# Stacked queries copied on the chip instead of through a scratch, with the first bias read moved ahead of the stacked keys

## The chip, the cores and the metric

The kernel runs on all 8 cores of one Trainium2 chip, as one program. Core c works on batch c // 2 and one half of its 512 tokens (256 query rows). Nothing is exchanged between cores. The metric is the device time of one execution in microseconds (us), that of the slowest core; the median over runs is compared.

## What is computed

One decoder layer with a layer norm behind each part: self-attention with a relative position term (16 heads of 16), cross-attention to 1024 context tokens (16 heads of 64, rotated keys), and a mixture of 8 experts with a shared one. The change touches only the self-attention and the start of the cross-attention's keys. Cut to that:

```python
Q = (q @ Wq + bq).reshape(b, s, h, d).transpose(0, 2, 1, 3)      # h = 16, d = 16
K = (q @ Wk + bk).reshape(b, s, h, d).transpose(0, 2, 1, 3)
V = (q @ Wv + bv).reshape(b, s, h, d).transpose(0, 2, 1, 3)
scores = jnp.einsum('bhid,bhjd->bhij', Q, K) / jnp.sqrt(d)
rel_idx = jnp.clip(pos[None, :] - pos[:, None] + MAX_REL, 0, 2 * MAX_REL)
scores = scores + jnp.einsum('bhid,ijd->bhij', Q, rel_table[rel_idx])
attn = jax.nn.softmax(scores, axis=-1)
ctx = jnp.einsum('bhij,bhjd->bhid', attn, V)
# cross-attention: keys, values = layer_norm(context) @ Wkv, keys rotated by cos and sin
```

## The kernel before

Each engine runs a list of instructions written out by hand, in order; semaphores tie the engines together. An instruction that waits holds up all that stands behind it on its engine. What matters here is the order of these lists from the start to the first steps of the self-attention loop.

**Projections.** TensorE (PE) computes the queries (line 634), the keys (641) and the values of the self-attention (`values_self(0)` and `values_self(1)`, 650). ACT writes the high parts of queries and keys (`q_hl`, `k_hl`, lines 1046 and 1049), DVE the remainders (`query_rest`, `key_rest`, 1285 and 1280).

**Stacking.** A score is one product over 96 rows: three stacked pieces of 32 rows (`STACK` 3, `HP` 32). `qst` holds the queries by pairs of heads, with the rows of the other head of a pair at zero. POOL clears it (499). The queries go to a DRAM scratch (419) and come back as six transfers (428). `kst` is filled by twelve transfers (448) of 128 KB, three for each group j of head pairs.

**Context.** The context arrives in four transfers (415). DVE takes its statistics (`context_stats`, 1294; `layer_norm_stats`, 137 to 143), ACT a logarithm and an exponential, DVE the inverse roots and the shift (149 to 151, 1306). Then for each quarter i of the context ACT normalises (`normalise_context(i)`, 1064), PE turns (`turn_context(i)`, 664), DVE applies the gains (`gain_context(i)`, 1327), ACT rounds the high part (`high_context(i)`, 1068) and DVE or POOL takes the low part (`low_context(i)`, 390). The weights are split alike (ACT 1060, POOL 504, DVE 1312). PE then makes pieces of cross-attention keys (`keys(i)`, 697, twelve matmuls) and values (`values(i)`, 711, six matmuls).

**Self-attention.** For every unit n (a head and one half of the query rows, 32 units) PE makes `relative(n)` (725), ACT copies it to `r_sb` (1121), and for each pair mm of units SP writes it to DRAM (`relative_out(mm)`, 439) and reads it back with a skewed stride as the bias (459). `scores(n)` (PE, 732) and the bias are joined on DVE (`biased(n)`, 1363), ACT takes the exponential (1127), PE turns the probabilities (`turn`, 744) and weighs the values (758). PE may make `relative(n)` only when ACT has copied n units (`r_done`). PE makes `relative(0)` to `relative(6)`, `scores(0)`, `keys(0)`, `keys(1)` and `values(0)` to `values(3)` ahead of the loop. In step n of the loop PE makes `relative(n + 8)` (in step 0 `relative(7)` and `relative(8)`), `scores(n + 1)`, the pieces that `STEPS` names, and from step 3 on `turn(n - 3)`. ACT's list runs one step behind.

`high_key(0)` (ACT, 1106) is the first write into a place that `k_hl` and `q_hl` share with the cross-attention's keys. So it waits until all of `kst` is filled. It stands in ACT's list behind the copies of `relative(7)` and `relative(8)` and the exponential of unit 0, and ahead of the copy of `relative(9)`.

Of the kernel before, what the change touches and what calls it, by code (L numbers as in the profile page):

```python
# [11 lines left out]

# [147 lines left out]
def decoder_layer(nc, io, out, ctx):  # L160
    def scratch(name, shape):
        return nc.dram_tensor(f"scratch_{name}", shape, F32, kind="Internal").ap()

    scr_q = scratch("q", (2, D, NQ))
# [8 lines left out]
    PREP_Q, PREP_K, PREP_V, C_BANKS = (0, 4), (1, 2), (3, 1), (7, 0, 3, 4)  # L173
# [19 lines left out]
    eps = m.sb("eps", [P, 1])  # L193
    x_work = m.sb("x_work", [P, 5, 2 * QT])
# [67 lines left out]
    ident_done, q_zero, consts, o_clear, tails_zero, moe_zero, eps_done = m.sems(  # L262
        "ident_done q_zero consts o_clear tails_zero moe_zero eps_done")

    k_mm, q_mm, v_mm, k_hi, k_lo, q_hi, q_lo, v_done, qscr_out, k_in, q_in = m.sems(
        "k_mm q_mm v_mm k_hi k_lo q_hi q_lo v_done qscr_out k_in q_in")
# [29 lines left out]
    def plan(**pieces):  # L296

        steps = {}
        for what, places in pieces.items():
            for i, at in places.items():  # L300
                for step, chunk in zip(at, CHUNKS[-len(at):]):
# [4 lines left out]
                 values={4: (2, 3), 5: (6, 7), 6: (10, 11), 7: (14, 15), 8: (21, 22), 9: (23, 24), 10: (25, 26), 11: (29, 30),  # L306
# [4 lines left out]
    FIRST_PIECES = [("keys", 0), ("values", 0), ("keys", 1), ("values", 1), ("values", 2), ("values", 3)]  # L311
# [81 lines left out]

    def down_bank(k, t):

        return UP_BANKS[(k + 1) % 2][0] if k == NK - 1 and t else DOWN_BANKS[k % 2]
# [11 lines left out]
    def _(sp):  # L408
# [8 lines left out]
        for c in range(KC):  # L417
            sp.wait_ge(q_lo, c + 1)
            sp.dma_start(scr_q[:, c * P:(c + 1) * P, :].rearrange("t p n -> p t n"), q_hl[:, :, c, :].bitcast(F32)).then_inc(qscr_out, 16)
        for kv_ in range(2):  # L420
            sp.dma_start(stage_0[:, kv_], io["xWkv"][0, kv_]).then_inc(w_in[0][kv_], 16)
        sp.wait_ge(qscr_out, 16 * KC)
        sp.wait_ge(q_zero, 1)
        for r, part_q in enumerate(PARTS_Q):
            for a in range(2):
                r0 = r * HP + a * DH
                src = scr_q[part_q].rearrange("(pr a d) n -> a d pr n", a=2, d=DH)[a]
                sp.dma_start(qst[r0:r0 + DH, :, a, :].bitcast(F32), src).then_inc(q_in, 16)
# [13 lines left out]
        sp.wait_ge(k_lo, KC)  # L442
        for r, part_k in enumerate(PARTS_K):
            if r == STACK - 1:
                relative_out(0)
            for j in range(P // HP):
                dst = kst[r * HP:(r + 1) * HP].rearrange("x (c j) n -> x j c n", j=P // HP)[:, j]
                sp.dma_start(dst.bitcast(F32), k_hl[j * HP:(j + 1) * HP, part_k].bitcast(F32)).then_inc(k_in, 16)
        for mm in range(NM):
            if mm and mm + 1 < NM:  # L450
                relative_out(mm + 1)
# [8 lines left out]
            if mm == 0:  # L460
                relative_out(1)
            if mm in (1, 2, 3, 4):

                kv_, c = (1, 1, 0, 0)[mm - 1], (mm - 1) % 2
                sp.wait_ge(clo_done, CT // 2)
                sp.dma_start(stage_1[:, kv_, c], io["xWkv"][1, kv_, :, c]).then_inc(w_in[1][kv_], 16)
            if mm == 5:
                sp.dma_start(x_and_biases[:, 0:QT * D], io["x_and_biases"][:, 0:QT * D]).then_inc(xo_in, 16)
            if mm == 6:
# [24 lines left out]
    def _(pool):  # L494
# [4 lines left out]
        pool.memset(qst[:].bitcast(F32), 0.0).then_inc(q_zero, 1)  # L499
# [8 lines left out]
        pool.wait_ge(q_zero, 1)  # L508
# [23 lines left out]
        spread_trig(0)  # L532
        split_keys_weights(0)
        pool.wait_ge(wlok_done, 1)
        spread_trig(1)
# [10 lines left out]
        def low_key(i):  # L546

            _, _, _, k_hi, k_lo = kk(i)
            if i == 0:

                pool.wait_ge(k_in, 16 * STACK * (P // HP))
                pool.wait_ge(qscr_out, 16 * KC)
# [8 lines left out]
        low_context(pool, 1)  # L561
        keys(0)
        low_context(pool, 2)
# [59 lines left out]
    def _(pe):  # L623
# [43 lines left out]
        pe.wait_ge(wv_in, 16)  # L667
        values_self(0)
        pe.wait_ge(ident_done, 2)
        turn_context(0)  # L670
        values_self(1)
        turn_context(1)

# [45 lines left out]
        def relative(n):  # L719
# [4 lines left out]
            pe.wait_ge(r_done, n)  # L724
            pe.matmul(ps[:, MISC, 0:n_cols - first], qst[0:ROWS, h // 2, h % 2, qt * P:(qt + 1) * P], rel_x[0:ROWS, first:n_cols],  # L725
                      start=True, stop=True).then_inc(r_mm, 1)

        def scores(n):
            qt, h = divmod(n, H)
            if n >= 2:  # L730
                pe.wait_ge(ttr_done, n - 1)
            pe.matmul(ps[:, S_BANKS[n % 2], :], qst[0:ROWS, h // 2, h % 2, qt * P:(qt + 1) * P], kst[0:ROWS, h // 2, :],  # L732
# [51 lines left out]


        keys(0)
        turn_context(2)
        pe.wait_ge(q_in, 16 * 2 * STACK)
        pe.wait_ge(rel_done, 1)
        pe.wait_ge(k_lo, KC)  # L790
        relative(0)
        values(0, (0,))
        relative(1)
        values(0, (1,))
        turn_context(3)
        relative(2)
        keys(1)
        relative(3)
        values(1)
        relative(4)  # L800
        values(2)
        relative(5)
        values(3)
        relative(6)
        pe.wait_ge(k_in, 16 * STACK * (P // HP))
        scores(0)
        for n in range(SELF_STEPS):
# [3 lines left out]
            if n + 1 < N:  # L811
# [223 lines left out]
    def _(act):  # L1035
        act.dma_start(w_self[:, 0], io["Wq"]).then_inc(wq_in, 16)
        act.dma_start(w_self[:, 1], io["Wk"]).then_inc(wk_in, 16)
        act.dma_start(w_self[:, 2], io["Wv"]).then_inc(wv_in, 16)
# [605 lines left out]
```

## Time and profile before

| | us |
|---|---|
| median of 3 runs | 244.88 |
| lowest and highest | 244.31, 247.21 |
| profiled execution | 244.61 |
| its span on the slowest core (core 3) | 242.8 |
| spans of the 8 cores | 236.1 to 242.8 |

The span runs from the first to the last instruction of a core; some 1.8 us of the profiled execution's time lie around it. Times in the rows are us from the start of the span of the core named, and core 3 where none is named. A row of a timeline gives start, duration, engine, line and operation; in square brackets stands how long the engine had been idle before and what released it. PEclk is TensorE's granted clock in tenths of full speed.

### The profile page before, as it was taken

The numbers are of one execution on the slowest core, as the hardware profiler recorded it, in microseconds if no ns is written. First come the engines' busy times: TensorE is split into PE (matmuls) and PEld (weight loads), VectorE is DVE, ScalarE is ACT, GpSimd is POOL, SyncE is SP. The second block draws the span as 40 slices with busy tenths as digits, with TensorE's granted clock in tenths as the row PEclk, the third lists the DMA queues.
The fourth block names the chain that finished last, engine by engine and source line by source line (L and its number), as shares of the span: only waits on it lengthen the run. The fifth ranks groups of instructions, "written<-read, shape, count | busy, mean of one in ns | idle before, by whom it ended". The sixth has DMA issues, their size and how long they took to land.

```text
span 242.8 us, 6231 instructions; the slowest of 8 cores (236.1 to 242.8 us)
## 1 busy us (share of the span) xinstructions
PE 216.2 (89%) x2472; PEld 167.2 (69%) x2472; DVE 158.4 (65%) x300; ACT 125.2 (52%) x237; POOL 94.5 (39%) x106
## 2 busy tenths in 40 slices
PE   6862996999999899999989999999899999989980
PEld 6532784878888677877877777676666775857850
DVE  3266791557797776731659957897665487657874
ACT  2116744688889795445326455655245443013771
POOL 6065982334436860421088725069300000000550
PEclk9997798599999999999999999999999999999997
DMA  5999755878857765130000001307996000000001
GB/s 130 230 335 189 154 146 182 255 205 271 236 191 206 235 198 99 24 151 0 0 3 3 3 3 27 151 0 96 181 196 142 3 3 3 0 0 0 3 0 43
DMA packets 16508, 26.08 MB, mean 107 GB/s; under 512 B 1696, under 2 KB 12704, under 8 KB 16192
## 3 DMA queue, kind: packets, MB, share of 16 engines
q1 hardware_dynamic: 14272, 21.75, 31.7%
q0 software_dynamic: 1488, 2.88, 7.7%
q10 hardware_dynamic: 720, 1.05, 1.8%
q8 instruction: 20, 0.33, 0.6%
q14 instruction: 8, 0.07, 0.1%
HBM read 20.43 MB, written 6.55 MB: 111 GB/s over the span
## 4 chain that ended last, share of the span: by engine, by line
PE 72%; DVE 9%; DMA 7%; issue 4%; ACT 3%; POOL 2%; SPq 1%; DVEq 0%; ACTq 0%; POOLq 0%
PE ps L893 12%; PE ps L876 10%; PE ps L697 9%; PE ps L711 8%; PE ps L744 6%; DMA ctx_in<-in_ctx 5%; PE ps L758 3%; PE ps L923 3%; PE ps L732 3%; PE ps L907 3%; PE ps L847 2%; PE ps L725 2%; DMA scratch_r<-r_sb 2%; PE ps L977 1%; PE ps L782 1%
## 5 line engine op out<-in xcount | busy, mean ns | idle before, releaser
L1225 ACT ACTIVATE probs<-ps 128x1024 f32<-128x1024 f32 x32 | 31.1, 1023 | 29.1 <-PE ps L876 29.1
L1482 DVE TENSOR_SCALAR probs<-probs 128x1024 f32<-128x1024 f32 x32 | 25.2, 794 | 17.1 <-ACT probs L1225 17.1
L543 POOL TENSOR_TENSOR key<-rot_a,rot_b 128x256 f32<-128x256 f32 x16 | 13.9, 867 | 56.9 <-DVE rot_b L1346 56.8
L402 POOL TENSOR_TENSOR result<-result,part 128x512 f32<-128x512 f32 x6 | 7.0, 1160 | 55.7 <-ACT part L1259 55.7
L1363 DVE CUSTOM_DVE_ANT_0 sc<-ps,bias 128x512 f32<-128x512 f32 x32 | 21.6, 683 | 10.1 <-DMA bias<-scratch_r 5.8
L558 POOL TENSOR_TENSOR k_l<-key,k_h 128x512 fp32r<-128x512 f32 x16 | 22.4, 1397 | 13.6 <-ACT k_h L1106 13.6
L876 PE MATMUL ps<-q,k_h 32*128 32x256 f32 x512 | 25.0, 290 | 0.3 <-DVE q L1447 0.3
L1127 ACT ACTIVATE probs<-sc,neg_max 128x512 f32<-128x512 f32 x32 | 23.3, 727 | 2.7 <-PE ps L744 2.1
L876 PEld LDWEIGHTS ps<-q,k_h 32*128 32x128 f32 x512 | 18.8, 185 | 5.7 <-issue 5.0
L1371 DVE COPY probs_t<-ps 128x512 f32<-128x512 f32 x21 | 14.5, 691 | 12.5 <-PE ps L744 12.4
L1488 DVE TENSOR_TENSOR pairs<-probs 128x1024 f32<-128x1024 f32 x16 | 21.4, 1338 | 0.6
L697 PE MATMUL ps<-c_hi,w_hi 128*128 128x256 f32 x64 | 20.0, 313 | 0.7 <-DVE rot_b L1346 0.7
L744 PE MATMUL ps<-ident,probs 128*128 128x128 f32 x128 | 19.4, 274 | 0.9 <-DVE probs_t L1371 0.7
L1121 ACT COPY r_sb<-ps 128x256 f32<-128x256 f32 (+1 forms) x32 | 13.7, 428 | 10.9 <-PE ps L725 7.3
L697 PE MATMUL ps<-c_lo,w_hi 128*128 128x256 f32 x64 | 18.6, 290 | 0.0
L697 PE MATMUL ps<-c_hi,w_lo 128*128 128x256 f32 x64 | 18.5, 290 | 0.0
L744 PEld LDWEIGHTS ps<-ident,probs 128*128 128x128 f32 x128 | 14.7, 140 | 5.3 <-issue 4.3
L711 PE MATMUL ps<-w_hi,c_hi 128*128 128x512 f32 x32 | 14.0, 437 | 1.9 <-issue 1.9
L893 PE MATMUL ps<-probs,val 128*32 128x256 f32 x256 | 15.5, 382 | 0.0
L697 PEld LDWEIGHTS ps<-c_hi,w_hi 128*128 128x128 f32 x64 | 12.6, 197 | 3.2 <-issue 3.0
L725 PE MATMUL ps<-rel_x,qst 96*128 96x256 f32 (+1 forms) x32 | 12.7, 397 | 2.3 <-ACT r_sb L1121 2.2
L1345 DVE TENSOR_TENSOR rot_a<-ps,trig 128x512 f32<-128x512 f32 x16 | 11.0, 685 | 5.1 <-POOL key L544 2.7
(189 smaller groups left out, 501.7 us busy)
## 6 DMA issues: line engine op xcount, KB each, us to landing
scratch_r<-r_sb SPq DMA_DIRECT2D x12, 384.0 KB, 3.6
bias<-scratch_r SPq DMA_DIRECT2D x8, 384.0 KB, 4.5
bias<-scratch_r SPq DMA_DIRECT2D x8, 256.0 KB, 4.8
kst<-k_hl SPq DMA_DIRECT2D x12, 128.0 KB, 3.5
moe_up<-in_upT POOLq DMA_DIRECT2D x4, 352.0 KB, 10.0
ctx_in<-in_ctx SPq DMA_DIRECT2D x4, 256.0 KB, 11.1
stage<-in_xWkv SPq DMA_DIRECT2D x2, 512.0 KB, 8.2
stage<-in_xWkv SPq DMA_DIRECT2D x4, 256.0 KB, 5.7
```

The lines of the kernel that those rows point to most:

```text
L558: pool.tensor_tensor(k_lo, key[:, i % 2], k_hi.bitcast(F32), ALU.subtract).then_inc(klo_done, 1)
L697: mm = pe.matmul(ps[:, keys_bank(i), part * QUARTER:(part + 1) * QUARTER], w[:, 0, c, cols], a[:, tokens, c, :], start=(c == n == part == ...
L711: mm = pe.matmul(ps[:, values_bank(i), :], a[:, t, c, :], w[:, 1, c, :], start=(c == n == 0), stop=(c == KC - 1 and n == 2))
L725: pe.matmul(ps[:, MISC, 0:n_cols - first], qst[0:ROWS, h // 2, h % 2, qt * P:(qt + 1) * P], rel_x[0:ROWS, first:n_cols], start=True, stop= ...
L744: mm = pe.transpose(ps[:, PT_BANK, s * P:(s + 1) * P], probs_1[:, u % P1_RING, s * P:(s + 1) * P], ident[:])
L876: mm = pe.matmul(ps[:, h, kk_ * NQ:(kk_ + 1) * NQ], k_part[mine, 2 * g + part, t * P:(t + 1) * P], q2[mine, p % 2, part_q, part, :], start ...
L893: mm = pe.matmul(ps[h * XR:(h + 1) * XR, XO_BANK, part * NQ:(part + 1) * NQ], value_place(half, 2 * j + kk_)[:, o:o + XR], probs_2[:, (2 * ...
L1127: act.activation(probs_1[:, n % P1_RING, :], sc[:, n % SC_RING, :], ACT.Exp, scale=-1.0, bias=neg_max[:, n:n + 1], accum_out=den[:, n:n + ...
L1225: act.activation(probs_2[:, b % PROBS], ps[:, 2 * a:2 * a + 2, :], ACT.Exp, scale=XD ** -0.5).then_inc(exp2_done, 1)
L1363: dve.tensor_tensor_reduce(sc[:, n % SC_RING, :], ps[:, S_BANKS[n % 2], :], bias[:, mm % 3, n % 2, :], -DH ** -0.5, BIG, ALU.add, ALU.min, ...
L1482: dve.tensor_scalar(probs_2[:, b % PROBS], probs_2[:, b % PROBS], CLIP_HI, CLIP_LO, ALU.min, ALU.max).then_inc(clip_done, 1)
L1488: dve.tensor_tensor(pairs[:, d % 2], both[:, :, 0], both[:, :, 1], ALU.add).then_inc(add2_done, 1)
```

## The change

`qst` is no longer filled through DRAM. ACT and DVE write it with 24 copies of 32 rows and 512 elements (`stacked_queries`): ACT 12 with a per-row scale, DVE 12 as a multiplication with a per-row scalar. The scale is a column of ones and zeros (`head_rows`, ten small memsets on DVE), which makes the zero rows; POOL's clearing of `qst` is dropped. ACT's transfer of the relative table is issued third instead of fifth. `relative(0)` to `relative(3)` and `values_self(1)` stand ahead of the context's first turn on PE. SP reads bias 0 ahead of the stacked keys, and fills these group by group (`stacked_keys(j)`), each with a semaphore of its own, groups 2 and 3 inside the loop over mm. `values(2)` and `values(3)` move into the loop of steps. Four later transfers of weights and two of inputs are issued two turns of mm later.

Banks and the plan of the loop:

```diff
-    PREP_Q, PREP_K, PREP_V, C_BANKS = (0, 4), (1, 2), (3, 1), (7, 0, 3, 4)
+    PREP_Q, PREP_K, PREP_V, C_BANKS = (0, 4), (1, 5), (3, 6), (7, 0, 3, 4)
...
-                 values={4: (2, 3), 5: (6, 7), 6: (10, 11), 7: (14, 15), 8: (21, 22), 9: (23, 24), 10: (25, 26), 11: (29, 30),
+                 values={2: (0, 1), 3: (2, 3), 4: (3, 4), 5: (6, 7), 6: (10, 11), 7: (14, 15), 8: (21, 22), 9: (23, 24), 10: (25, 26), 11: (29, 30),
...
-    FIRST_PIECES = [("keys", 0), ("values", 0), ("keys", 1), ("values", 1), ("values", 2), ("values", 3)]
+    FIRST_PIECES = [("keys", 0), ("values", 0), ("keys", 1), ("values", 1)]
...
+    def stacked_queries(r, j, a):
+
+        return (qst[r * HP:(r + 1) * HP].rearrange("x (c j) a n -> x j a c n", j=P // HP)[:, j, a],
+                q_hl[j * HP:(j + 1) * HP, PARTS_Q[r]].bitcast(F32), head_rows[j * HP:(j + 1) * HP, a:a + 1])
```

SP's list (the two writes of the scratch and the six reads into `qst` go too):

```diff
+        sp.dma_start(stage_0[:, 0], io["xWkv"][0, 0]).then_inc(w_in[0][0], 16)
...
+        relative_out(0)
+        sp.dma_start(stage_0[:, 1], io["xWkv"][0, 1]).then_inc(w_in[0][1], 16)
+        bias_in(0)
+        sp.wait_ge(k_lo, KC)
+        stacked_keys(0)
+        relative_out(1)
+        stacked_keys(1)
+        for mm in range(1, NM):
+            if mm + 1 < NM:
+                relative_out(mm + 1)
+            bias_in(mm)
+            if mm < 3:
+                stacked_keys(1 + mm)
```

POOL's list:

```diff
-        pool.memset(qst[:].bitcast(F32), 0.0).then_inc(q_zero, 1)
...
         spread_trig(0)
+        spread_trig(1)
         split_keys_weights(0)
-        pool.wait_ge(wlok_done, 1)
-        spread_trig(1)
```

PE's list up to the loop:

```diff
+        values_self(0)
+        pe.wait_ge(ident_done, 2)
+        relative(0)
+        values_self(1)
+        relative(1)
+        relative(2)
+        relative(3)
+        turn_context(0)
+        turn_context(1)
+        pe.wait_ge(k_lo, KC)
         keys(0)
+        relative(4)
         turn_context(2)
...
+        relative(5)
+        scores(0)
+        pe.wait_ge(v_done, 2)
+        values(0)
+        relative(6)
         turn_context(3)
...
+        scores(1)
         keys(1)
...
         values(1)
```

ACT's list, ahead of the loop. Between `high_stacked(2, 0)` and `relative(2)` stand the logarithm and the exponential of the context's variance. `high_key(0)` now waits for the four semaphores of the stacked keys and for both kinds of stacked queries:

```diff
+        def high_stacked(j, r):
+            for a in range(2):
+                dst, src, rows_ = stacked_queries(r, j, a)
+                act.activation(dst, src, ACT.Identity, scale=rows_).then_inc(q_act, 1)
+
+        high_stacked(0, 0)
+        high_stacked(0, 1)
...
         high_keys(0)
+        high_stacked(1, 0)
+        high_keys(1)
+        high_stacked(1, 1)
+        relative(0)
+        relative(1)
+        high_stacked(2, 0)
...
+        relative(2)
+        relative(3)
         act.wait_ge(crs_done, 1)
         normalise_context(0)
         split_weights(0, 0)
         normalise_context(1)
         high_context(0)
         split_weights(0, 1)
+        high_stacked(2, 1)
+        high_context(1)
+        relative(4)
         normalise_context(2)
+        relative(5)
+        relative(6)
         normalise_context(3)
...
-                act.wait_ge(k_in, 16 * STACK * (P // HP))
-                act.wait_ge(qscr_out, 16 * KC)
+                for stacked_in in k_in:
+                    act.wait_ge(stacked_in, 16 * STACK)
```

DVE's list, ahead of the loop. Behind the first part come the layer norm's statistics, then `key_rest(1)`, then the roots and the shift:

```diff
+        low_stacked(0)
+        low_stacked(1)
+        context_stats(0)
+        low_stacked(2)
+        low_stacked(3)
+        context_stats(1)
+        key_rest(0)
+        context_stats(2)
+        context_stats(3)
...
+        values_self(0)
+        high_stacked(0)
         gain_context(0)
-        values_self(0)
+        values_self(1)
         low_context(dve, 0)
         gain_context(1)
         split_values_weights(0)
+        high_stacked(1)
...
+        gain_context(2)
+        rotate(0)
+        biased(0)
+        gain_context(3)
+        biased(1)
+        rotate(1)
```

## Rows read from the trace of the kernel before

**Rows 1.** The page: busy time by engine, and the 40 slices of the span.
```profile
PE 216.2 (89%) x2472; PEld 167.2 (69%) x2472; DVE 158.4 (65%) x300; ACT 125.2 (52%) x237; POOL 94.5 (39%) x106
...
PE   6862996999999899999989999999899999989980
...
PEclk9997798599999999999999999999999999999997
```

**Rows 2.** Transposes of probabilities (line 744), window 0 to 60: core 3, core 6.
```profile
L744 PE MATMUL ps<-ident,probs x24: 270/272/300, 49.5 to 59.2; 128*128 128x128 f32 x24
...
L744 PE MATMUL ps<-ident,probs x36: 271/273/302, 44.9 to 59.3; 128*128 128x128 f32 x36
```

**Rows 3.** Timeline of PE, 14 to 50 us.
```profile
14.01 1.89 PE L650 MATMUL ps<-w_self,xT 128*128 128x256 f32 x8
22.65 1.09 PE L664 MATMUL ps<-ident,ctx_in 128*128 128x128 f32 x4 [6.75 <-ACT ctx_in L1064]
23.53 3.62 PE L650 MATMUL ps<-w_self,xT 128*128 128x256 f32 x8
27.62 0.36 PE L697 MATMUL ps<-c_hi,w_hi 128*128 128x256 f32 x1
...
41.55 0.58 PE L725 MATMUL ps<-rel_x,qst 96*128 96x256 f32 x1 [2.16 <-ACT r_sb L1121]
...
46.25 0.41 PE L725 MATMUL ps<-rel_x,qst 96*128 96x256 f32 x1
...
48.30 0.38 PE L725 MATMUL ps<-rel_x,qst 96*128 96x256 f32 x1
```

**Rows 4.** Timeline of ACT, 12 to 45 us.
```profile
12.50 0.69 ACT L1049 ACTIVATE k_hl<-ps,vectors 128x512 fp32r<-128x512 f32 x1 [1.24 <-PE ps L641]
...
21.42 1.09 ACT L1064 ACTIVATE ctx_in<-ctx_in,c_shift,c_rstd 128x256 f32<-128x256 f32 x2 [1.40 <-DVE c_shift L1306]
...
42.24 0.37 ACT L1121 COPY r_sb<-ps 128x256 f32<-128x256 f32 x1 [0.75 <-PE ps L725]
...
44.35 0.60 ACT L1106 CAST k_h<-key 128x512 fp32r<-128x512 f32 x1
```

**Rows 5.** DVE multiplications with per-row scalars, SBUF to SBUF, and POOL's trig copies.
```profile
L1400 DVE TENSOR_SCALAR lat<-x_res,x_moments,x_rstd x2: 405/410/414, 119.1 to 119.4; 128x256 f32<-128x256 f32 x2
...
L1482 DVE TENSOR_SCALAR probs<-probs x32: 629/695/1231, 128.1 to 202.7; 128x1024 f32<-128x1024 f32 x32
...
L527 POOL COPY trig<-trig x6: 1032/1038/1377, 17.9 to 28.6; 32x1024 f32<-32x1024 f32 x6
```

**Rows 6.** Timeline of DVE, 11 to 40 us.
```profile
11.29 0.48 DVE L1285 SCALAR_TENSOR_TENSOR q_hl<-ps,vectors,q_hl 128x256 fp32r<-128x256 f32 x1 [0.97 <-ACT q_hl L1046]
...
16.20 0.75 DVE L1294 BATCH_NORM_STATS2 c_stats<-ctx_in 128x6 f32<-128x256 f32 x2 [0.71 <-DMA ctx_in<-in_ctx]
...
17.97 0.99 DVE L143 SCALAR_TENSOR_TENSOR c_var<-c_work 128x8 f32<-128x8 f32 x1
18.88 0.74 DVE L1280 SCALAR_TENSOR_TENSOR k_hl<-ps,vectors,k_hl 128x512 fp32r<-128x512 f32 x1
...
20.09 0.17 DVE L150 SCALAR_TENSOR_TENSOR c_work<-c_work,c_var 128x8 f32<-128x8 f32 x1
...
25.46 1.04 DVE L390 TENSOR_TENSOR c_lo<-ctx_in,c_hi 128x512 fp32r<-128x512 f32 x1
...
40.03 0.69 DVE L1363 CUSTOM_DVE_ANT_0 sc<-ps,bias 128x512 f32<-128x512 f32 x1 [3.44 <-DMA bias<-scratch_r]
```

**Rows 7.** The chain of waits: start, duration, what; one piece of keys, one of values.
```profile
33.07 1.44 PE ps L697 x12
...
34.63 1.41 PE ps L711 x6
```

**Rows 8.** Line 448 (stacked keys): duration of an issue, and time to landing.
```profile
L448 SPq DMA_DIRECT2D kst<-k_hl x12: 585/588/752, 22.1 to 34.6; - x12
...
DMA to landing us min/median/max: 2.8/3.5/3.9
```

More of the change, by code:

```diff
@@ L11 @@
 from contextlib import ExitStack
+from itertools import product
 import numpy as np
@@ L439, in relative_out, with stacked_keys, bias_in @@
             sp.dma_start(dst, r_sb[:, mm % 2, :, first:last]).then_inc(r_out[mm % 2], 16)
[L442 to L446, printed above, removed]
+        def stacked_keys(j):
+            for r, part_k in enumerate(PARTS_K):
                 dst = kst[r * HP:(r + 1) * HP].rearrange("x (c j) n -> x j c n", j=P // HP)[:, j]
[L448 to L451, printed above, removed]
+                sp.dma_start(dst.bitcast(F32), k_hl[j * HP:(j + 1) * HP, part_k].bitcast(F32)).then_inc(k_in[j], 16)
+        def bias_in(mm):
             sp.wait_ge(r_out[mm % 2], 16 * (mm // 2 + 1))
@@ L1049, in high_keys, with relative @@
             act.activation(k_hl[:, 0, c, :], ps[:, PREP_K[c], :], ACT.Identity, bias=bias_qk[:, 1, c:c + 1]).then_inc(k_hi, 1)
-        high_keys(0)
+        def relative(n):
+            first, n_cols, at = self_r(n)
+            mm = n // 2
+            if mm >= 2:
+                act.wait_ge(r_out[mm % 2], 16 * (mm // 2))
+            act.wait_ge(tails_zero, 1)
+            act.wait_ge(r_mm, n + 1)
+            act.copy(r_sb[:, mm % 2, n % 2, at:at + n_cols - first], ps[:, MISC, 0:n_cols - first]).then_inc(r_done, 1)
+        high_keys(0)
+        high_stacked(1, 0)
[4 more added lines that the diff above has]
+        high_stacked(2, 0)
         act.wait_ge(cvar_done, 1)
@@ L1098, in high_key @@
             if i == 0:
[L1100 to L1101 removed]
+                for stacked_in in k_in:
+                    act.wait_ge(stacked_in, 16 * STACK)
+                act.wait_ge(q_act, 12)
+                act.wait_ge(q_dve, 12)
                 act.wait_ge(v_mm, 2)
@@ L1288, in _ @@
         dve.memset(eps[:], EPS).then_inc(eps_done, 1)
+        for a in range(2):
+            dve.memset(head_rows[:, a:a + 1], float(a)).then_inc(rows_done, 1)
+        dve.wait_ge(rows_done, 2)
+        for j, a in product(range(P // HP), range(2)):
+            dve.memset(head_rows[j * HP:j * HP + DH, a:a + 1], 1.0 - a).then_inc(rows_done, 1)
         dve.memset(r_sb[:, :, :, RDATA:].rearrange("p s h w -> p (s h) w"), 0.0).then_inc(tails_zero, 1)
@@ L1298, in _, with low_stacked @@
         query_rest(1)
-        for i in range(CT // 2):
-            context_stats(i)
+        dve.wait_ge(rows_done, 10)
+        dve.wait_ge(q_lo, KC)
+        def low_stacked(j):
+            for a in range(2):
+                dst, src, rows_ = stacked_queries(2, j, a)
+                dve.tensor_scalar(dst, src, rows_, None, ALU.mult).then_inc(q_dve, 1)
+        low_stacked(0)
[7 more added lines that the diff above has]
+        context_stats(3)
         dve.wait_ge(c_st, CT)
         layer_norm_stats(dve, link, c_stats, CT, c_mean[:], c_var[:], c_work, cvar_done)
-        key_rest(0)
+        key_rest(1)
         dve.wait_ge(croot_done, 1)
@@ L1328, in gain_context, with high_stacked @@
                                   ALU.mult, ALU.add).then_inc(ct_done, 1)
+        def high_stacked(r):
+            for a in range(2):
+                dst, src, rows_ = stacked_queries(r, P // HP - 1, a)
+                dve.tensor_scalar(dst, src, rows_, None, ALU.mult).then_inc(q_dve, 1)
+        values_self(0)
+        high_stacked(0)
         gain_context(0)
-        values_self(0)
+        values_self(1)
         low_context(dve, 0)
```

114 lines of the change are left out of this document (36 added, 78 removed).

## The prediction

> **What bounds the kernel now.** I read the busy shares first, then the slices, then one mark in each core, then the timelines up to that mark. TensorE is busy 89% of the span, and from the eighth slice on its digits are nearly all 9 [rows 1]. Only at the start are there holes, and there too its clock is below full: 7, 7, 8 and 5 tenths in slices 4, 5, 7 and 8. So what counts is when TensorE reaches its full list. As a mark I take the first transpose of probabilities, `turn(0)` in step 3. It starts at 49.5 on core 3 and 44.9 on core 6 [rows 2]; from the mark to the end are 242.8 - 49.5 = 193.3 and 236.1 - 44.9 = 191.2 us. Behind the mark the cores differ by 2 us, ahead of it by 4.6. A change of the start therefore goes through to the end, almost us for us.
>
> Ahead of the mark core 3 has two wide holes: 6.75 us before the first turn of the context at 22.65, and 2.16 us before `relative(7)` at 41.55 [rows 3]. Behind each the clock is half (1.2 of 2.4 GHz): `values_self(1)` takes 3.62 us where its twin, at full clock, took 1.89, and `relative(7)` 0.58 where 0.38 is seen at 48.30 [rows 3].
>
> **The change, by parts.** All times are for core 3.
>
> *Stacking on ACT.* A copy of 512 elements with a per-row operand is priced by the high part of the keys, 0.69 [rows 4], about 0.60 from start to start. Six copies follow the queries, so the two high parts of the keys come some 1.5 and 3 us behind the queries' end, still ahead of the statistics. ACT was idle there. `relative(0)` and `relative(1)` are then copied by 18.9. This part costs nothing as long as ACT is free when the variance arrives (near 20.5); if it is not, each copy costs 0.60.
>
> *Stacking on DVE.* Eight copies stand between `query_rest(1)` and the last statistics. A copy lies between 0.41 for 256 elements and 0.63 for 1024 [rows 5]: about 0.48, 0.40 from start to start; bounds 0.30 and 0.60. Before, the last statistics waited for the context and ended at 16.95 [rows 6]. Now DVE, free at 11.7, has 8 x 0.40 = 3.2, four pairs of statistics at 0.75 = 3.0 and `key_rest(0)`, 0.66: it ends at 18.6. Late by **1.6** (bounds 0.8 to 3.2). What is late next is the shift, and with it all of the context. The other four copies fall into waits of DVE behind it.
>
> *POOL's copies under the statistics.* Both halves of the trig table are now copied in one piece, six at 1.04, from about 17 to 24. In the row at 17.97 an eight-element operation took 0.99, its like at 20.09 took 0.17 [rows 6], while POOL ran such a copy. Before, only three copies could meet the statistics and roots; now all of them do. A hit costs 0.99 - 0.17 = 0.8 at most. I add somewhat less than one, **0.7** (bounds 0 and three hits, 2.5). The Trainium skill (SBUF — State Buffer, Who interferes with whom) says that a VectorE operation with two SBUF inputs and a GpSimd one that reads SBUF exclude each other for a whole instruction; the trace agrees with it in these two rows. It holds the same for a multiplication with a scalar in its two-port mode, so by this page the stacked copies too could wait for POOL's work on the relative table; the sum would grow by one POOL copy, an estimate of 1 us.
>
> *The first keys.* The shift came at 21.4 and the first low context was done at 26.5 [rows 6, 4], 5.1 later. The shift now comes at 21.4 + 1.6 + 0.7 = 23.7, so `keys(0)` can begin at **28.8** (before: 27.62 [rows 3]).
>
> *From there to the loop.* `values_self(1)` (1.9) and four relatives (0.2 each) are done in the old hole, and `values(2)` and `values(3)` (1.41 each) are put off. What is left costs, at full clock: `keys(0)` and `keys(1)` 1.44 each, `values(0)` and `values(1)` 1.41 each [rows 7], two turns 0.6 each (1.09 at half clock [rows 3]), three relatives and two scores some 0.2 each: 8.0 with rounding up. But `relative(4)` must be copied by ACT before `normalise_context(2)`, and `turn_context(2)` waits for that; the same with `relative(6)` and `turn_context(3)`. Each time TensorE waits for a copy (0.37) and a pair of normalisations (1.09) [rows 4], 1.5 with the way there: 3.0. The clock will be half at 28.8, since TensorE did little for 10 us. `keys(0)` alone then costs 1.1 more, and with part of what follows 1.6. Loop entry: 28.8 + 8.0 + 3.0 + 1.6 = **41.4**, the same as before (41.55), but with 2.8 us of values still to do.
>
> *In the loop.* SP issues the last group of stacked keys behind `relative_out(3)`, which waits for ACT's copy of `relative(7)`, and behind bias 2. Let that copy end at t = 41.4 + 0.9 = 42.3. Four issues stand ahead of the last transfer, 0.59 for one of keys [rows 8] and less for the other two, 2.1 in all; 3.5 later it lands [rows 8]: t + 5.6. `high_key(0)` waits for it, and ACT is there at t + 1.7. Behind it stands the copy of `relative(9)`, and `relative(10)` waits for that: it can begin at t + 5.6 + 0.6 + 0.4 = t + 6.6 [rows 4]. TensorE, with `keys(2)` and `values(2)` in front, is there at t + 3.7. **It waits 2.9.** Before, `relative(10)` began at 46.25 [rows 3]; now at 48.9. Behind it come half of `values(3)` (0.7), a wait of about 1.0 for `relative(11)` (ACT has an exponential, a copy of values and `high_key(1)` to catch up), two scores, and 1.4 of pieces: `turn(0)` at t + 10.7 = 53.0, with 0.7 of `values(4)` put off behind it. That is 53.7 against 49.5: +4.2. After the wait the clock may fall as it did at 41.55: the old ramp took 49.5 - 41.55 = 7.95 for work that in the new count takes 12.3 less 2.8 of values and 3.9 of waits, 5.6, so slow clock and small waits cost it 2.3. A quarter of that, **0.6**, I add; the wait of 1.0 would hide part of it.
>
> **Bias.** Bias 0 is now read ahead of all stacked keys, near 22.5; `biased(0)` moves from 40.03 [rows 6] to about 35. It gains nothing, as TensorE's list behind it is late.
>
> **Sum.** 1.6 + 0.7 - 1.2 (the first keys were held until 27.62 by `values_self(1)`, not by the context) = 1.1 at `keys(0)`; then -1.3 until the loop (41.4 - 41.55 = -0.2 in all), +2.8 put off, +2.9 and +1.0 of waits, less 2.3 of slow clock that the old loop entry had, +0.6: **+4.8**. The profiled execution took 244.6, so 249.4; the median shown is 0.3 higher: **249.7**.
>
> **Rivals.**
>
> *The stacked keys cost nothing.* If TensorE itself runs at half clock in steps 0 and 1, it reaches `relative(10)` at t + 6.8, and the wait is hidden; or the keys land early (2.8 [rows 8]). Then 2 to 4 us fall away: about 246.5. For it: behind the old hole of 2.16 the clock stayed half. Against: ahead of t TensorE is busy for 4 us.
>
> *The bias chain, not TensorE, set the mark* (the other side). On core 3 DVE waited 3.44 for the first bias and TensorE 2.16 for ACT at the loop's entry [rows 3, 6]. If all of the ramp hangs on that round trip, the mark moves with `biased(0)`, by 5: 239.8. It decides only if TensorE's list has 5 us of air between 41.5 and 49.5. Against: its rows stand nearly end to end there, and it also gets 2.8 us more to do.
>
> *Everything late at once on one core.* The slowest of eight counts, and the clock differs by core. Half clock from 28.8 to the loop (+1.6), and again behind the wait (+2.2), POOL at its bound (+1.8): 253 to 255.
>
> *The change doesn't do what it says.* If `relative(0)` had to wait for the table or the copies, nothing would lie in the old hole: +1, within the range.
>
> **Chances.** The forecast (wait for the stacked keys seen, 247.5 to 252) 0.55; the wait hidden, 244 to 247.5, 0.22; worse than 252, 0.13; the bias chain, below 244, 0.10. Leaving out most of the last and the far end of the third gives 243.5 to 254.5. Two per cent is 4.9 us, about what can be told from no change here. Above 249.8: 0.45. Below 240: 0.07. Between: 0.48.
>
> **What would show it.** Right: the shift (line 1306) near 23.5; `keys(0)` near 29, at half clock; two waits of TensorE of 1.5 on `normalise_context`; ACT idle for some 4 us before the first `high_key`, released by a transfer to `kst`; `relative(10)` behind it; the first transpose near 53 on the slowest core; from there 191 to 194 us to the end. Wrong: the mark at or below 49.5, no wait before `high_key(0)`, or a stretch behind the mark that is longer or shorter by more than 1 us.

## The result, and the profile after

The changed kernel takes 251.87 us (median; 251.14 to 253.41), the kernel before, run beside it, 245.93 us. The ratio is 1.0253, 95% interval 1.0163 to 1.0343: slower, by 5.9 us of median; whether by more than 2% the interval leaves open. Some executions, of every version, fall into a slower state of the chip; all times, ratios and mean spans below leave these out. The forecast was 249.7, +4.8. The profiled execution took 251.49; its slowest core is core 5, with a span of 249.6.

The page of the changed kernel: busy time by engine, and two of the slices.

```profile
PE 217.5 (87%) x2472; PEld 166.1 (67%) x2472; DVE 165.7 (66%) x322; ACT 133.3 (53%) x249; POOL 90.2 (36%) x105
...
PEclk9995559979999999999999999999999999999996
```

The first transposes of probabilities, on core 5 and on core 6 (line 754, window 0 to 60):

```profile
L754 PE MATMUL ps<-ident,probs x12: 270/272/300, 55.0 to 59.5; 128*128 128x128 f32 x12
...
L754 PE MATMUL ps<-ident,probs x20: 270/272/300, 51.8 to 59.3; 128*128 128x128 f32 x20
```

Read beside [rows 1] and [rows 2]: TensorE's own work is the same (217.5 for 216.2), and so is the number of matmuls. The clock is at half in slices 4 to 6. From the mark to the end are 249.6 - 55.0 = 194.6 and 243.6 - 51.8 = 191.8 us, about as before. So the loss lies ahead of the mark. Timeline of PE, core 5, 20 to 55 us:

```profile
20.68 0.58 PE L729 MATMUL ps<-rel_x,qst 96*128 96x256 f32 x1 [2.56 <-ACT r_sb L1082]
23.49 1.12 PE L668 MATMUL ps<-ident,ctx_in 128*128 128x128 f32 x4 [2.22 <-ACT ctx_in L1103]
...
27.57 0.55 PE L694 MATMUL ps<-c_hi,w_hi 128*128 128x256 f32 x1 [1.04 <-DVE c_lo L393]
27.92 0.42 PE L694 MATMUL ps<-c_lo,w_hi 128*128 128x256 f32 x1
...
32.22 1.11 PE L668 MATMUL ps<-ident,ctx_in 128*128 128x128 f32 x4 [1.53 <-ACT ctx_in L1103]
...
38.27 0.66 PE L668 MATMUL ps<-ident,ctx_in 128*128 128x128 f32 x4 [1.53 <-ACT ctx_in L1103]
...
41.81 0.28 PE L729 MATMUL ps<-rel_x,qst 96*128 96x256 f32 x1
...
50.43 0.44 PE L729 MATMUL ps<-rel_x,qst 96*128 96x256 f32 x1 [3.88 <-ACT r_sb L1082]
...
54.97 0.60 PE L754 MATMUL ps<-ident,probs 128*128 128x128 f32 x4
```

Line 668 is `turn_context`, 694 `keys`, 729 `relative`. The old hole of 6.75 us [rows 3] is still there, cut into pieces of 0.5 to 2.6 by four short relatives. Then come two waits of 1.53, and in the loop one of 3.88 ahead of `relative(10)`, which the kernel before did not have [rows 3]. Windows of core 5 give the clock between (columns: window, its length, busy time and instructions of PE, PEld, DVE, ACT, POOL, granted clock, DMA share, GB/s):

```profile
16.00:28.00 12.00, 4.85 (x19) 3.18 (x18) 10.92 (x26) 8.44 (x17) 8.62 (x7) 0.66 0.73 204
28.00:38.00 10.00, 7.22 (x26) 5.83 (x25) 6.10 (x10) 4.09 (x9) 1.28 (x1) 0.55 0.34 61
```

From 28 to 38 the clock is at its lower level (1.2 of 2.4 GHz) nearly all the time. ACT and SP show where the wait of 3.88 comes from.

Timeline of ACT, core 5, 8 to 51 us:

```profile
8.96 2.69 ACT L1065 ACTIVATE qst<-q_hl,head_rows 32x512 fp32r<-32x512 f32 x4
...
22.35 1.09 ACT L1103 ACTIVATE ctx_in<-ctx_in,c_shift,c_rstd 128x256 f32<-128x256 f32 x2 [0.61 <-DVE c_shift L1354]
...
42.49 0.38 ACT L1082 COPY r_sb<-ps 128x256 f32<-128x256 f32 x1
...
49.49 0.62 ACT L1153 CAST k_h<-key 128x512 fp32r<-128x512 f32 x1 [4.98 <-issue]
50.01 0.37 ACT L1082 COPY r_sb<-ps 128x256 f32<-128x256 f32 x1
```

Timeline of SP's queue, core 5 (line 436 `relative_out`, 452 bias, 442 stacked keys):

```profile
34.05 0.37 SPq L436 DMA_DIRECT2D scratch_r<-r_sb  x1
34.52 0.42 SPq L452 DMA_DIRECT2D bias<-scratch_r  x1
34.98 1.86 SPq L442 DMA_DIRECT2D kst<-k_hl  x3
42.90 0.37 SPq L436 DMA_DIRECT2D scratch_r<-r_sb  x1
43.37 0.41 SPq L452 DMA_DIRECT2D bias<-scratch_r  x1
43.82 1.86 SPq L442 DMA_DIRECT2D kst<-k_hl  x3
```

And line 442 as a group, with the time from issue to landing on its last line:

```profile
L442 SPq DMA_DIRECT2D kst<-k_hl x12: 586/594/1246, 21.8 to 45.1; - x12
...
DMA to landing us min/median/max: 3.0/3.9/5.5
```

The copy of `relative(7)` ends at 42.87 (this is t of the forecast). Only then does SP write it out, issue a bias, and issue the last three transfers, the last at 45.1. The cast at 49.49 is `high_key(0)`. It waited 4.98, put down to "issue", since the profile sees no engine that it waited for; the last transfer was under way, 49.49 - 45.1 = 4.4 us. The copy behind it frees `relative(10)`. So the first bias is early, but the last stacked keys, which nothing of the computation holds back, are late: they stand behind a write that waits for the loop.

DVE's timeline, core 5, 9 to 36 us:

```profile
9.50 1.89 DVE L1338 TENSOR_SCALAR qst<-q_hl,head_rows 32x512 fp32r<-32x512 f32 x4
...
12.20 2.44 DVE L1338 TENSOR_SCALAR qst<-q_hl,head_rows 32x512 fp32r<-32x512 f32 x4
...
17.90 0.90 DVE L141 TENSOR_SCALAR c_mean<-c_work 128x8 f32<-128x8 f32 x1
18.72 0.16 DVE L142 TENSOR_SCALAR c_work<-c_work 128x8 f32<-128x8 f32 x1
...
18.98 0.92 DVE L144 SCALAR_TENSOR_TENSOR c_var<-c_work 128x8 f32<-128x8 f32 x1
...
21.22 0.89 DVE L152 SCALAR_TENSOR_TENSOR c_rstd<-c_work,c_rstd 128x8 f32<-128x8 f32 x1
22.15 0.17 DVE L1354 SCALAR_TENSOR_TENSOR c_shift<-c_mean,c_rstd 128x8 f32<-128x8 f32 x1
...
35.48 0.68 DVE L1410 CUSTOM_DVE_ANT_0 sc<-ps,bias 128x512 f32<-128x512 f32 x1
```

The stacked copies as a group, and POOL's copies of the trig table, same core:

```profile
L1338 DVE TENSOR_SCALAR qst<-q_hl,head_rows x8: 471/492/942, 9.5 to 14.2; 32x512 fp32r<-32x512 f32 x8
```

```profile
16.65 6.57 POOL L530 COPY trig<-trig 32x1024 f32<-32x1024 f32 x6 [1.86 <-DMA trig<-in_trig]
```

A stacked copy costs 0.47 to 0.94 us, 0.54 in the mean of eight; POOL works on the relative table from 10.1 to 14.8. Three of the eight-element operations take 0.9 in place of 0.16 while POOL copies the trig table (16.65 to 23.2).

Single cores differ by some us in their start, so I compare means over the eight cores of a profiled execution. This table is worked out from the timelines of all cores: start of the first normalisation, of `keys(0)`, of `high_key(0)` and of the mark; then the span, and the mark of the latest core.

```
                          normalise  keys(0)  high_key(0)  mark   span   latest mark
before                      20.0      25.8      41.5       46.8   239.4     49.5
after                       22.2      27.4      48.5       54.2   247.4     55.8
after, again                22.4      27.7      48.5       54.2   247.6     56.3
stacked keys early          22.8      28.1      43.9       49.3   243.2     51.6
normalisations early        22.3      27.7      44.6       50.6   244.7     51.9
DVE copies late             21.3      30.6      51.2       56.8   250.6     58.9
trig split                  21.9      27.1      48.0       53.8   248.0     56.6
after, spare products       22.9      28.4      48.0       53.7   245.7     56.3
both moves                  22.7      28.0      40.3       45.7   239.3     47.6
both, spare products        22.2      27.6      40.5       46.0   238.4     46.9
the same, again             22.9      28.2      40.9       46.4   238.8     49.0
the same, bias late         23.1      28.4      41.2       46.7   238.7     48.8
before, spare products      20.2      26.6      41.9       47.2   240.5     49.0
```

In the nine executions of the changed start in which nothing ahead of it was moved, the first normalisation lies anywhere from 22.2 to 23.1, so differences under 1 us between single executions say little.

### The profile page after: what moved, and what is told of

Same layout as the page of the kernel before. It is cut to its first block, busy times and chain, and to the rows that moved or that the text cites. A ratio compares the mean times of both kernels' runs of the same rounds, so it can differ in the third digit from the quotient of the medians.

```text
span 249.6 us, 6271 instructions; the slowest of 8 cores (243.6 to 249.6 us)
## 1 busy us (share of the span) xinstructions
PE 217.5 (87%) x2472; PEld 166.1 (67%) x2472; DVE 165.7 (66%) x322; ACT 133.3 (53%) x249; POOL 90.2 (36%) x105
## 3 DMA queue, kind: packets, MB, share of 16 engines
q10 hardware_dynamic: 720, 1.05, 1.5%
## 4 chain that ended last, share of the span: by engine, by line
PE 67%; DVE 12%; ACT 6%; issue 6%; DMA 5%; POOL 2%; SPq 1%; DVEq 0%; ACTq 0%; POOLq 0%
PE ps L905 11%; PE ps L888 10%; PE ps L708 8%; PE ps L694 7%; PE ps L754 5%; PE ps L935 3%; PE ps L768 3%; PE ps L919 3%; PE ps L742 2%; DMA scratch_r<-r_sb 2%; PE ps L859 2%; DMA w_self<-in_Wq 2%; DVE qst L1338 2%; PE ps L729 2%; PE ps L989 1%
## 5 line engine op out<-in xcount | busy, mean ns | idle before, releaser
L888 PE MATMUL ps<-q,k_h 32*128 32x256 f32 x512 | 25.5, 290 | 1.0 <-issue 0.7
L1427 DVE COPY probs_t<-ps 128x512 f32<-128x512 f32 x21 | 14.5, 691 | 14.8 <-PE ps L754 14.8
L1544 DVE TENSOR_TENSOR pairs<-probs 128x1024 f32<-128x1024 f32 x16 | 21.4, 1338 | 0.6
L729 PE MATMUL ps<-rel_x,qst 96*128 96x256 f32 (+1 forms) x32 | 13.5, 421 | 8.5 <-ACT r_sb L1082 8.5
L708 PE MATMUL ps<-w_hi,c_hi 128*128 128x512 f32 x32 | 14.6, 456 | 0.3 <-issue 0.3
```

The lines of the kernel that those rows point to most:

```text
L708: mm = pe.matmul(ps[:, values_bank(i), :], a[:, t, c, :], w[:, 1, c, :], start=(c == n == 0), stop=(c == KC - 1 and n == 2))
L888: mm = pe.matmul(ps[:, h, kk_ * NQ:(kk_ + 1) * NQ], k_part[mine, 2 * g + part, t * P:(t + 1) * P], q2[mine, p % 2, part_q, part, :], start ...
L1544: dve.tensor_tensor(pairs[:, d % 2], both[:, :, 0], both[:, :, 1], ALU.add).then_inc(add2_done, 1)
```

## The experiments

**The changed kernel once more**, as the measure for three runs on the same chip.

> The changed kernel itself once more, as the base of the others on this chip. All theories: 251 to 253 us, 1.02 to 1.03 of the kernel before, first transpose of probabilities near 55 us on the slowest core (54.97 in its first trace).

252.74 us, ratio 1.0285 (1.0235 to 1.0335).

**Stacked keys early.** All four groups are issued in one go.

```diff
         stacked_keys(1)
+        stacked_keys(2)
+        stacked_keys(3)
         for mm in range(1, NM):
...
-            if mm < 3:
-                stacked_keys(1 + mm)
```

> SP issues groups 2 and 3 of the stacked keys right behind group 1, ahead of relative_out(2), where its queue stood idle from 27.1 to 34.05 us. Theory A (ACT's wait of 4.98 us ahead of the first k_h cast, and TensorE's 3.88 us behind it, come from the last group of stacked keys): both waits go, half clock behind them goes too, 3.9 to 5 us less than the changed kernel, about 247.4. Theory B (something else would hold ACT or TensorE there as long: the bias read of mm 2, the key from POOL): within 1 us of the changed kernel. The reads of bias 1 can come some 2 us later only if SP is not through by the time relative(5) is copied, which the trace does not suggest.

248.16 us, ratio 1.0096 (1.0057 to 1.0136), 0.019 less than the changed kernel beside it: 4.6 us. SP's queue, ACT and PE on core 5, in this order:

```profile
25.22 6.08 SPq L442 DMA_DIRECT2D kst<-k_hl  x9
```

```profile
45.88 0.19 ACT L1164 ACTIVATION_READ_ACCUMULATOR probs<-sc,neg_max 128x1 f32 x1
45.97 0.61 ACT L1153 CAST k_h<-key 128x512 fp32r<-128x512 f32 x1
```

```profile
47.95 0.28 PE L729 MATMUL ps<-rel_x,qst 96*128 96x256 f32 x1
...
51.45 0.60 PE L754 MATMUL ps<-ident,probs 128*128 128x128 f32 x4
```

The cast follows the exponential at once, `relative(10)` waits for nothing, and its 0.28 is that of the full clock. The wait and the slow stretch behind it are gone, with one edit that touches only the place of the transfers. The cause of the larger part of the loss is shown.

**Normalisations early.** ACT normalises the last two quarters of the context ahead of the copy of `relative(4)`.

```diff
+        normalise_context(2)
+        normalise_context(3)
         relative(4)
-        normalise_context(2)
         relative(5)
         relative(6)
-        normalise_context(3)
```

> ACT normalises context quarters 2 and 3 ahead of the copy of relative(4), the order of the kernel before; nothing else moves. Theory A (TensorE's two waits of 1.53 us ahead of turns 2 and 3 come from ACT's order): both waits go and the ramp is 3.0 us shorter up to relative(7), where the wait for the stacked keys comes 3 us earlier too, since it hangs on relative(7): 3 us less, about 249. Theory B (the clock or the stacked keys set the mark by themselves): the time saved is waited for again, within 1 us.

250.06 us, ratio 1.0189 (1.0154 to 1.0224), 0.0096 less than beside it: 2.4 us. PE on core 5:

```profile
32.73 0.60 PE L668 MATMUL ps<-ident,ctx_in 128*128 128x128 f32 x4
...
44.09 0.58 PE L729 MATMUL ps<-rel_x,qst 96*128 96x256 f32 x1 [3.13 <-ACT r_sb L1082]
```

The turn waits for nothing now. The wait for the stacked keys stays, since it hangs on the copy of `relative(7)` and comes sooner with it.

**DVE copies late.** Four of the eight copies that stand between the statistics go behind the shift.

```diff
         context_stats(0)
-        low_stacked(2)
-        low_stacked(3)
         context_stats(1)
...
                                  ALU.mult, ALU.mult).then_inc(crs_done, 1)
+        low_stacked(2)
+        low_stacked(3)
```

> DVE's stacked low parts of groups 2 and 3 (four copies, 2.44 us in the trace) move from ahead of the second statistics to behind the context's shift. Theory A (the copies on DVE hold up the context): the shift (22.15 us in the trace) comes 1.5 to 2.4 us earlier, if the context has landed, and the time falls by as much: about 250. Theory B (the context is not on the path, as other work fills in for it): within 0.5 us.

A miss: 255.68 us, ratio 1.0413 (1.0374 to 1.0453), 3 us slower than the changed kernel beside it, not faster. DVE, core 0:

```profile
21.61 0.26 DVE L150 TENSOR_TENSOR c_work<-c_rstd 128x8 f32<-128x8 f32 x1 [1.27 <-ACT c_rstd L1095]
...
23.03 0.17 DVE L1352 SCALAR_TENSOR_TENSOR c_shift<-c_mean,c_rstd 128x8 f32<-128x8 f32 x1
23.23 2.46 DVE L1338 TENSOR_SCALAR qst<-q_hl,head_rows 32x512 fp32r<-32x512 f32 x4
...
26.45 2.13 DVE L1380 TENSOR_SCALAR qst<-q_hl,head_rows 32x512 fp32r<-32x512 f32 x2
28.62 1.00 DVE L1374 TENSOR_SCALAR ctx_in<-ps,vectors 128x256 f32<-128x256 f32 x2
```

The two copies at 26.45 (line 1380) as a group:

```profile
L1380 DVE TENSOR_SCALAR qst<-q_hl,head_rows x2: 475/1104/1732, 26.5 to 28.1; 32x512 fp32r<-32x512 f32 x2
```

POOL, same core:

```profile
25.41 2.50 POOL L508 TENSOR_TENSOR w_lo<-stage,w_hi 128x1024 fp32r<-128x1024 f32 x1 [1.30 <-ACT w_hi L1099]
```

Taking the copies out of the statistics brought the first normalisation only some 1 us forward (21.3 for 22.2 and 22.4 in the mean), not the 1.5 to 2.4 of theory A: on this core DVE now waited for ACT, which had its own stacked copies ahead of the logarithm. But behind the shift the copies hold `gain_context(0)` (line 1374), at 28.62 where it came at 25.05 on this core in the changed kernel, and with it all pieces of keys: `keys(0)` 3.2 us later in the mean. Of the two copies at 26.45 the first took 1.73 and ended at 28.18, just behind POOL's subtraction (25.41 to 27.91); the second took 0.47, as at 9.50 above. The Trainium skill (SBUF — State Buffer, Who interferes with whom) says that when VectorE is in a two-port mode, whichever of it and GpSimd issues first has their shared port pair for its whole instruction, and the other stops; these rows agree. So the 1.6 of my first term was not DVE's alone to give back.

**Trig split.** Only half of POOL's trig copies stand ahead of the split of the key weights, as in the kernel before.

```diff
         spread_trig(0)
-        spread_trig(1)
         split_keys_weights(0)
+        pool.wait_ge(wlok_done, 1)
+        spread_trig(1)
```

> The changed kernel with POOL's second half of the trig table behind the split of the keys' weights again, as in the kernel before. Theory A (the second three POOL copies of 1.04 us meet the roots of the layer norm on DVE): one or two operations of 0.9 on eight elements fall to 0.17, the shift comes 0.7 us earlier, 0.7 us less than the changed kernel if nothing else moves. Theory B (the later copies now meet gains and low parts on DVE, or make rotate(0) wait): no gain, or up to 2 us more.

252.67 us, ratio 1.0276 (1.0223 to 1.0329): no difference that can be told from the changed kernel's 1.0285. The shift comes 0.5 sooner in the mean of the cores (21.4 for 22.0), one to three of the small operations still take 0.9 beside the three copies that are left, and by the mark 0.4 is left, no more than runs differ.

**Both moves**, early stacked keys and early normalisations.

> Both edits that shortened the changed kernel together: stacked keys 2 and 3 issued behind group 1, and ACT's normalisations 2 and 3 ahead of relative(4). Theory A (two separate waits): the gains add up, 4.8 and 3.0 less than the changed kernel, about 245, level with the kernel before. Theory B (they cover the same time): about 248, as with the keys alone. The mark should stand near 46.5 us in the mean of the cores, with the first keys still at 27.4 to 28.

244.48 us, ratio 0.9913 (0.9876 to 0.995). The mean mark shows that they add: 4.9 and 3.6 us alone, 8.5 together. The changed kernel's loss is gone, and the mean mark is 1.0 us ahead of that in the trace of the kernel before.

**Both moves and spare products.** TensorE multiplies the identity by itself in its hole, into a bank that is overwritten later. The trace records each of these products as two.

```diff
         relative(2)
+        for _ in range(14):
+            pe.matmul(ps[:, C_BANKS[0], 0:P], ident[:], ident[:], start=True, stop=True)
         relative(3)
+        for _ in range(14):
+            pe.matmul(ps[:, C_BANKS[0], 0:P], ident[:], ident[:], start=True, stop=True)
         turn_context(0)
```

> As e8_two, and TensorE makes 14 spare products of the identity behind relative(2) and 14 behind relative(3), into a bank that nobody reads, in holes of 2.6 and 2.2 us. Theory A (half clock from the first turn to values(0) costs 3 to 4 us of TensorE's time, as the holes ahead of it lower the clock): the turns and keys(0) run at full clock, 12 matmuls in 1.44 instead of 2.7 us, and the time falls by 2 to 3.5 us against e8_two. Theory C (TensorE waits for ACT and DVE there anyway): the clock rises, the time stays within 1 us.

242.32 us, ratio 0.9834 (0.9798 to 0.987). The clock slices of the pages, first without and then with the spare products:

```profile
PEclk9997569999999999999999999999999999999995
```

```profile
PEclk9999979999999999999999999999999999999997
```

The granted clock, mean over cores and runs, rises from 0.965 to 0.985, and the mean span falls by 1.5 us (239.7 to 238.2). But the mean mark did not move (45.7 and 46.0), as theory C has it: on core 5 the half clock only changed its place. Without the products it lay on `keys(0)`, and the matmuls of `values(0)` took 0.40; with them `keys(0)` ran at full clock, and most matmuls of `values(0)`, behind new waits, took 0.63. The gain lies behind the mark: from there to the end are 193.6 us in the mean without the spare products, and 192.1 to 192.4 in the four executions that have both moves and the products. Part of it can be seen in the cross-attention (lines 888 and 905, from 150 us on): without the products TensorE stands still there for 1.2 to 1.6 us on four of the eight cores, for nothing that the profile shows; with them, at these lines, on none. Why products at 17 to 24 us take away waits past 150 us no run shows.

**The same, with the last DVE copies moved as well**, `low_stacked(3)` behind the split of the value weights.

> As e10_two_warm, and DVE's stacked low part of group 3 (two copies, some 1.2 us with what they wait for POOL) moves from ahead of the second statistics to behind the split of the values' weights, where DVE has 2 us free. Theory A (copies ahead of the statistics delay the context): 0.5 to 1.2 us less than e10_two_warm. Theory B (the context's landing or ACT's own stacked copies set the shift): within 0.3 us of it.

242.38 us, ratio 0.9822 (0.9794 to 0.985): as without the move.

The last four runs were made together on one chip.

> The fastest version so far (stacked keys issued early, normalise_context(2) and (3) ahead of relative(4), spare products in the hole), unchanged, as the measure for the two runs beside it on this chip. Both theories: ratio 0.980 to 0.987, mean mark near 46.

242.62 us, ratio 0.9835 (0.9784 to 0.9887), as expected.

**The first bias late again**, in that version.

```diff
-        bias_in(0)
         sp.wait_ge(k_lo, KC)
...
         stacked_keys(3)
+        bias_in(0)
```

> Edit: in that version the first bias is read behind all four groups of stacked keys again, not ahead of them, as in the kernel before. Question: what the early bias is worth where nothing else holds the loop up. On core 5 biased(0) came at 33.5 there and waited for the scores, not for the bias. Read last, the bias is issued near 31 and lands 4 to 4.5 us later, so biased(0) comes near 35.5. Theory A (prediction: the early bias gains nothing): biased(0) has more than 2 us to spare, the mark stays, ratio as the run beside it within 0.003. Theory B: the round of the first scores through bias, exponential and transposes sets the mark once the stacked keys are early: 1 to 2 us slower than the run beside it, ratio 0.005 to 0.008 higher.

242.73 us, ratio 0.9834 (0.9774 to 0.9893), and a mean span of 238.4 in both. The bias is issued at 30.40 rather than 22.89 on core 5, and `biased(0)` comes right behind `rotate(0)` in both (33.68 and 35.32): it does not wait. In this version the early bias is worth nothing that can be measured.

**The changed kernel with spare products alone.**

> Edit: the changed kernel, all of its waits left in, with 14 spare identity products behind relative(2) and 14 behind relative(3), so that TensorE is busy ahead of turn_context(0). Question: what the half clock at the first keys costs while the wait for the stacked keys stands. Theory A (the term of 1.6 us in the prediction): keys(0) takes 1.6 us in place of 2.7, the loop is entered 1 to 1.6 us sooner, and the wait for the last stacked keys moves with it, since they are issued behind the copy of relative(7): 1 to 1.6 us less than the changed kernel, ratio about 1.02. Theory B: what is won at keys(0) is lost in the waits for normalise_context, as in the version without them (mean mark unchanged there): same as the changed kernel, 1.025 to 1.03.

250.62 us, ratio 1.0192 (1.0106 to 1.0278). The intervals overlap too far to tell the two theories apart. The mark lies 25.3 us behind `keys(0)` in the mean, and 26.8 in the changed kernel: 1.5 for the clock, as theory A has it, but `keys(0)` itself came 1.0 later in this execution, which is as much as the start moves from one to the next.

**The kernel before with spare products alone**, ahead of its first turn of the context.

```diff
         values_self(0)
         pe.wait_ge(ident_done, 2)
+        for _ in range(36):
+            pe.matmul(ps[:, C_BANKS[0], 0:P], ident[:], ident[:], start=True, stop=True)
         turn_context(0)
```

> Edit: the kernel before, and nothing of the change; TensorE gets 36 spare products of the identity (128 columns each, into the bank that the first turn of the context overwrites) behind values_self(0), in its wide hole ahead of turn_context(0). Question: how much of the time of the fastest version so far (0.983) is the clock alone, which the kernel before could have had too. Theory A: values_self(1), which took 3.62 us at half clock, takes 1.9; the first keys were held until 27.6 by it, and their low context was done at 26.5, so keys(0) begins about 1 us sooner and at full clock; the mark (first transpose of probabilities) comes 1 to 1.5 us sooner: ratio 0.994 to 0.996, so that most of the 1.7% is the stacking on the chip. Theory B: the clock is most of it: the mark comes 2.5 us or more sooner, ratio 0.99 or below. Theory C: the spare products are in the way of nothing and help nothing, ratio 1.0.

243.75 us, ratio 0.9888 (0.9829 to 0.9947): theory B by its ratio, but the mark does not show it. PE, core 3:

```profile
15.16 8.20 PE L671 MATMUL ps<-ident 128*128 128x128 f32 x72
23.20 0.60 PE L664 MATMUL ps<-ident,ctx_in 128*128 128x128 f32 x4
23.64 1.89 PE L650 MATMUL ps<-w_self,xT 128*128 128x256 f32 x8
25.36 0.60 PE L664 MATMUL ps<-ident,ctx_in 128*128 128x128 f32 x4
```

`values_self(1)` takes 1.89 in place of 3.62 [rows 3]. But 36 products are too many: they fill 8.20 us, and the turn now waits for them. The mean of the first normalisations is 20.2, and the turns begin at 22 to 24. The mean mark is 47.2, for 46.8 in the trace of the kernel before. That trace is of an earlier execution, and its mean span of 239.4 lies 1.6 below that of the kernel before beside this run, so the marks do not settle where the gain arises. Over all runs of this group the mean span falls from 241.0 to 239.8 and the slowest core's from 244.7 to 241.9, so half of the gain is that the cores lie closer together. A shorter filling was not tried.

Against this run the version with both moves and spare products gains 1.4 us more in the mean span (238.4), and 1.1 us in the median (242.62 against 243.75); the intervals of the two ratios overlap. Of what that version gains on the kernel before, the spare products alone give 2.6 of 3.8 us by the medians and 1.2 of 2.6 us by the mean spans: half or more is had without the change.

## Why the prediction was right, and where it was off

**Mechanism and sign held.** The list reached the loop at 41.8 (forecast 41.4), with two waits of 1.53 (forecast 1.5) behind the copies of `relative(4)` and `relative(6)`. In the loop `high_key(0)` waited for the last stacked keys and held `relative(10)`. That the loop entry agrees to 0.4 is luck: two errors of 1.2 and 1.5 cancel in it (below).

**The mark came 1.4 late, and the stretch behind it was 0.6 longer.** The forecast says the first transpose near 53.0, but its sum has 0.6 more for slow clock behind the wait, and that lies ahead of the mark: 53.6, against 54.97. Behind the mark its terms give 193.3 + 0.7 = 194.0, against 194.6, just outside the 191 to 194 that it named. Together these are the 2.0 by which the spans differ; the profiled execution took 251.49 for 249.4. Step by step:

- *Shift and first keys*: the sum was right in the mean, its parts not quite. The normalisations moved by 2.2 in the mean, for 1.6 + 0.7. A copy on DVE cost 0.54, not 0.40. Eight took 0.6 more than at 0.47 each; the forecast had named 1 us for this and left it out of the sum. The kernel before already had two or three of the slow small operations on each core ([rows 6] names one), the changed one three or four: one more at 0.74, for my 0.7. `keys(0)` moved by 1.6 in the mean, for 1.1; on core 3, for which the forecast was made, it came at 27.74, not at 28.8.
- *"`keys(0)` alone then costs 1.1 more, and with part of what follows 1.6"*: mis-sized. On core 5 from `keys(0)` to the loop were 41.81 - 27.57 = 14.2. Less the 8.0 of work at full clock and the 3.1 of waits, the slow clock cost 3.1, twice the term; the window from 28 to 38 says why: the granted clock is 0.55 in it, on both sides of the first wait of 1.53. The early start (27.57 for 28.8) hid it in the sum.
- *"3.5 later it lands [rows 8]: t + 5.6"*: mis-sized by 0.9. It was 4.4, and the cast began at t + 6.6. I took the median of a group whose largest was 3.9; in the changed kernel the group runs from 3.0 to 5.5. Why this one took longer than the median no run shows. The wait was 3.88 for 2.9.
- *A wait of about 1.0 and 0.6 of slow clock behind `relative(10)`*: from there to the mark it took 4.54, for 4.1 + 0.6 = 4.7. The sum held, its parts did not: the clock was half for most of it (a matmul of values took 0.63, for 0.40 at full clock), which cost some 1.7 by an estimate from these rows, and `relative(11)` came at 52.41 with no wait to be seen.
- *2.8 of values put off*: no run takes this term alone.

**Against the mean the loss was larger.** The mean mark moved by 7.4 us, that of the latest core by 6.3 (49.5 to 55.8). I worked on core 3, the slowest before, whose mark came 2.7 later than the mean. Its context was 1.4 late (21.4 for 20.0), and its granted clock from 38 to 50 was 0.72, for 0.86 to 1.00 on the other cores. So "less 2.3 of slow clock that the old loop entry had" is a term of that core, and too large for the others. For the metric it was the right one to take.

**Rivals.** *The stacked keys cost nothing* fell: the early issue gives back 4.6 us. *The bias chain sets the mark* fell twice: `biased(0)` came at 35.48 for 40.03 [rows 6] while the mark went the other way, and in the version with both moves a late bias changed nothing. *Everything late at once* did not come in full, though its slow clock from the first keys to the loop was the real one. *The change doesn't do what it says* fell: four relatives do lie in the old hole.

## What to carry to other kernels

When a transfer that nothing holds back is queued behind one that waits for the loop, it becomes as late as the loop: look at each queue for the instruction that stops it, and put ahead of that one all that is ready. A hole that is cut by a few short operations can still leave the clock at its lower level, so cost what stands behind it at that level, waits and all. Before a restructured start is credited with a gain, give the old one the same cure: here spare products alone gave the kernel before 1.1% (0.5 to 1.7), the version with the stacking and both moves but no spare products 0.9% (0.5 to 1.2), and all together 1.7% (1.1 to 2.2).

## What the runs showed of the hardware

- While POOL copied the trig table, three small operations on DVE (128x8) took 0.9 to 1.05 on every core, and most of the others 0.16. A copy of 32x512 took 0.47, and 1.73 when it met a subtraction of POOL of 2.50. Between these three others passed at once (18.72 above) while POOL's copies ran back to back, so DVE is held for one copy of POOL at a time, not for the whole row of them.
- Four short relatives in the old hole did not lift the clock: the last of them took 0.58, as at 41.55 in [rows 3], and 14 products beside each of two of them did (slice 4 to 6: 9, 9, 7 for 7, 5, 6). The lift did not last: on core 5 the matmuls of `values(0)`, 8 us behind the products, were back at 0.63. The Trainium skill (TensorE: Matmul & The Clock Gate, Part 1) says that the clock follows how busy the array has been; the runs agree.
- With spare products at the start the cores lay closer together: the slowest core's span is 3.6 above the mean in the kernel before and 2.2 with them beside it, and 3.0 and 2.5 in the version with both moves. These are means of four to seven runs; the cause is not shown.
